# The experts' output sums of the loop on GpSimd and VectorE, with new preference numbers for the instruction order

**Profiler page.** The page is one execution under the profiler, slowest core; times in us unless marked ns, Lnnn a source line. Parts: engine busy times, 40 slices in busy tenths (PEclk is TensorE's granted clock), DMA queues, the critical chain, the costliest instruction groups (busy, mean ns, idle before and its releaser), DMA issues. The chain is left out here.

```text
span 3863.8 us, 69060 instructions
## 1 busy us (share of the span) xinstructions
PE 3493.0 (90%) x19335; PEld 2017.7 (52%) x19335; DVE 2480.1 (64%) x6663; ACT 2053.0 (53%) x5273; POOL 2006.8 (52%) x1884
## 2 busy tenths in 40 slices
PE   4789998999999999999999999999999999998687
PEld 2665655564555656455564645556464555633233
DVE  3423556665757666575766757676675767788773
ACT  4565564655545465554646555464655546444445
POOL 1001346655647555564755556475555647566554
PEclk9879999999999999999999999999999999998889
DMA  5232221211212121121212112121211222100000
GB/s 150 80 120 68 81 83 53 83 50 49 76 54 66 40 82 51 45 77 56 67 40 72 61 40 82 56 66 40 71 62 40 73 66 66 37 1 1 1 3 9
DMA packets 183266, 223.90 MB, mean 58 GB/s; under 512 B 14873, under 2 KB 163738, under 8 KB 166170
## 3 DMA queue, kind: packets, MB, share of 16 engines
q1 hardware_dynamic: 166002, 214.16, 17.2%
q10 hardware_dynamic: 16808, 4.52, 0.5%
HBM read 145.26 MB, written 73.40 MB: 57 GB/s over the span
## 5 line engine op out<-in xcount | busy, mean ns | idle before, releaser
L2358 PE MATMUL bank_X<-FPT,wf 128*128 128x512 f16 x4176 | 1020.5, 389 | 38.6 <-POOL FPT L1760 38.6
L1760 POOL TENSOR_TENSOR FPT<-xs,FPT 128x512 f16<-128x512 f32 x464 | 553.7, 1201 | 418.7 <-ACT FPT L1820 416.3
L2358 PEld LDWEIGHTS bank_X<-FPT,wf 128*128 128x128 f16 x4176 | 387.5, 100 | 533.9 <-issue 149.8
L1911 ACT ACTIVATE L<-L,nmx 128x256 f32<-128x256 f32 (+1 forms) x1024 | 480.7, 471 | 318.7 <-DVE nmx L2202 318.7
L1820 ACT ACTIVATE FPT<-xs 128x512 f16<-128x512 f32 x464 | 291.3, 628 | 608.8 <-DVE xs L2245 608.8
L1775 POOL TENSOR_TENSOR xs<-xs 128x512 f32<-128x512 f32 x324 | 413.1, 1275 | 355.9 <-DVE xs L2256 321.9
L2245 DVE TENSOR_TENSOR xs<-bank_X,f_xT 128x512 f32<-128x512 f32 x464 | 319.9, 690 | 412.3 <-PE bank_X L2483 391.1
L2447 PEld LDWEIGHTS bank_OV<-V,PT 128*128 128x128 f32 x3584 | 452.5, 194 | 40.9 <-issue 20.9
L2447 PE MATMUL bank_OV<-V,PT 128*128 128x64 f32 x3584 | 470.2, 273 | 2.2 <-ACT PT L1820 1.4
L2202 DVE CUSTOM_DVE_ANT_0 L<-bank_S,E 128x256 f32<-128x256 f32 (+1 forms) x1024 | 342.2, 386 | 181.8 <-PE bank_S L2426 138.3
L1820 ACT ACTIVATE PT<-bank_TP 128x512 f32<-128x512 f32 (+1 forms) x512 | 274.8, 537 | 229.0 <-PE bank_TP L2436 227.3
(11 more groups left out here) (308 smaller groups left out, 5542.4 us busy)
## 6 DMA issues: line engine op xcount, KB each, us to landing
E<-bias_scratch SPq DMA_DIRECT2D x128, 1024.0 KB, 4.8
bias_scratch<-G SPq DMA_DIRECT2D x128, 512.0 KB, 4.5
res_a<-in_L_attn_a_X SPq DMA_DIRECT2D x16, 256.0 KB, 2.9
out<-res_z ACTq DMA_DIRECT2D x13, 256.0 KB, 2.3
bias_scratch<-E SPq DMA_DIRECT2D x2, 1024.0 KB, 6.1
V<-in_L_attn_a_Wq SPq DMA_DIRECT2D x1, 512.0 KB, 4.6
V<-in_L_attn_a_Wk SPq DMA_DIRECT2D x1, 512.0 KB, 6.3
V<-in_L_attn_a_Wv SPq DMA_DIRECT2D x1, 512.0 KB, 7.6
```

The source lines that it names most:

```text
L1760: v.tensor_tensor(out=xparts[:, e % 4, 1], in0=xs[:, e % 4], in1=xparts[:, e % 4, 0], op=ALU.subtract).then_inc(lo_pool[g].sem, 1)
L1911: i = v.activation(L[:, u % LOGITS, h, lo:], L[:, u % LOGITS, h, lo:], ACT.Exp, bias=nmx[:, u % LOGITS, h:h + 1], scale=-1.0, accum_out=su ...
L2358: last = mm(to, w(i), xv(j), start=start and n == 0, stop=stop and n == 2)
```

**Starting point.**

| | us |
|---|---|
| median of three runs | 3862.32 |
| lowest, highest | 3852.54, 3872.08 |
| profiled execution | 3865.6 |
| its span | 3863.8 |

**Task.**

```python
x = x + attn_a(layernorm(x), ...)   # 16 heads, causal, window 128, relative bias
x = x + ffn(layernorm(x), ...)
x = x + attn_b(layernorm(x), ...)
x = x + ffn(layernorm(x), ...)

def ffn(hidden_states, sim_matrix, gates, q_proj, k_proj, v_proj, o_proj):   # E = 16 experts
    rw = gating(hidden_states, sim_matrix, gates)
    q = einsum('btc,ech,bte->bth', hidden_states, q_proj, rw)
    k = einsum('btc,ech,bte->bth', hidden_states, k_proj, rw)
    v = einsum('btc,ech,bte->bth', hidden_states, v_proj, rw)
    ao = causal_softmax(q @ k.T * scale) @ v
    return einsum('bth,ehc,bte->btc', ao, o_proj, rw)
```

**Modification.** VectorE does the second and the third addition in the loop's stages F1 and F2 too, under the signals that the last body has; GpSimd keeps the first. Four other things change with it: the gating steps of the next block stand at other places among the `ob` steps (ROUTE_AT), two tables of places (B_AT, TAIL_B) differ, all three tables of preferences that `in_order` uses (for the first bodies, the loop and the last body) hold new numbers, some for the weight steps "W" as well, and the three loads of query, key and value weights count on one semaphore, so that the first conversion waits for all three. The tables are cut to their first lines here.

```diff
@@ -46,7 +46,7 @@
 Q_STEPS = [("Q", "ln"), ("Q", "tr")] + [("Q", "r", g) for g in range(4)] + [("Q", "g", 0, q) for q in range(4)]
 PROLOGUE = [("A", "qk", j) for j in range(2 * HP)] + [("A", "v", t, h) for t in range(NT) for h in range(2)]
 
-B_AT = {7: ('B', 'bp', 1), 15: ('B', 'bp', 2), 19: ('B', 'bp', 3), 28: ('B', 'bo'), 32: ('B', 'br')}
+B_AT = {7: ('B', 'bp', 1), 15: ('B', 'bp', 2), 19: ('B', 'bp', 3), 28: ('B', 'bo'), 31: ('B', 'br')}
 
 
 def b_tile(t):
@@ -125,7 +125,7 @@
     return s + [(f, "tp", NT - 1), (f, "av")]
 
 
-ROUTE_AT = {0: ['ln'], 1: ['sq'], 2: ['tr'], 3: ['gl'], 5: ['ge'], 9: ['gt']}
+ROUTE_AT = {0: ['ln'], 2: ['sq'], 3: ['tr', 'gl', 'ge'], 9: ['gt']}
 
 
 def out_and_route(f, r):
@@ -143,7 +143,7 @@
             + [("R", "bc", "qkv", e) for e in range(AHEAD)])
 
 
-TAIL_B = [0, 6, 16, 30, 37, 38, 42, 54, 61, 71, 81, 84, 88, 92, 97, 102, 114, 118]
+TAIL_B = [0, 6, 16, 30, 37, 37, 42, 54, 61, 71, 81, 84, 88, 92, 97, 101, 111, 118]
 
 
 def tail_first():
@@ -244,7 +244,7 @@
         return [("pe", .47), ("act", .6)]
     if k == "t":
         return [("pe", .45), ("act", .6)] if late else [("pe", .24), ("act", .38)]
-    if k == "ob" and stage in TAIL:
+    if k == "ob":
         adds = [("pool", 1.18)] * (s[3] == 1) + [("dve", .62)] * (s[3] > 1)
         if s[3] == NE // EG - 1:
             adds += [("pool", .73), ("pool", .4), ("pool", .4)]
@@ -388,7 +388,7 @@
         x = (f, "ob", t, q if kind == "add" else NE // EG - 1)
         return x, 2 if kind == "add" else 5
 
-    if s[1] == "ob" and n == 2 and s[3] and s[0] in TAIL:
+    if s[1] == "ob" and n == 2 and s[3]:
         return [((s[0], "ob", s[2], s[3] - 1), 2 if s[3] > 1 else 1)]
     if s[1] == "ob" and n == 1:
         return [ends(s[0], *x) for x in slot_before(*s[2:])]
@@ -426,7 +426,7 @@
         return engine, stage
     if FAMILY[stage] in "BT":
         return engine, "B", k if engine == "dve" else ""
-    if k == "ob" and engine == "dve" and stage in TAIL:
+    if k == "ob" and engine == "dve":
         return engine, FAMILY[stage], "mult" if n == 1 else "add"
     if stage in SECOND:
         return engine, "G", {"pe": k if k in ("pt", "bc", "mm", "sc", "tp", "ob") else "", "dve": "", "act": k, "pool": ""}[engine]
@@ -438,724 +438,809 @@
-PREFER = {'A': 230,
-          'B': 214,
...
+PREFER = {'A': 319,
+          'B': 56,
...
@@ -1446,7 +1531,7 @@
 
         full = {n: BankUses(ctx, nc, f"full_{n}", [s for s in u if s[1] != "o"]) for n, u in USES.items()}
         free = {n: BankUses(ctx, nc, f"free_{n}", u) for n, u in USES.items()}
-        LANDED = ["wq0", "wq1", "wq2", "wr", "wb", "wd", "wc", "wh0", "wh2", "late"]
+        LANDED = ["wq", "wr", "wb", "wd", "wc", "wh0", "wh2", "late"]
         landed = {n: ctx.enter_context(nc.semaphore(f"landed_{n}")) for n in LANDED}
         made = ctx.enter_context(nc.semaphore("made"))
         filled = ctx.enter_context(nc.semaphore("filled"))
@@ -1480,7 +1565,7 @@
         x_hi = {g: signal(f"x_hi_{g}", keys, given=AHEAD * (g == "E")) for g, keys in made_in.items()}
         lo_pool = {g: signal(f"lo_pool_{g}", keys, given=AHEAD * (g == "E")) for g, keys in made_in.items()}
         out_hi = {f: signal(f"out_hi_{f}", ["x"]) for f in F}
-        added_by = {f: {"pool": [1], "dve": [2, 3]} if f in "EG" else {"pool": [1, 2, 3]} for f in F}
+        added_by = {f: {"pool": [1], "dve": [2, 3]} for f in F}
         out_adds = {f: {e: signal(f"out_add_{e}_{f}", [(t, q) for t in range(NT) for q in qs])
                         for e, qs in added_by[f].items()} for f in F}
         out_fold = {f: signal(f"out_fold_{f}", [(t, n) for t in range(NT) for n in range(2)]) for f in F}
@@ -1566,7 +1651,7 @@
         loads = [("wd", sim[:, :], f_sim), ("wd", wdown, b_wdown)]
         loads += [("wd", bdown[:, k:k + 1], b_bdown.rearrange("(p a) -> p a", a=1)) for k in range(3)]
         loads += [("wd", by_head(wup[:, j * C:(j + 1) * C]), up[:, j]) for j in range(2)]
-        loads += [(f"wq{j}", stage_qkv[j], w) for j, w in enumerate((a_wq, a_wk, a_wv))]
+        loads += [("wq", stage_qkv[j], w) for j, w in enumerate((a_wq, a_wk, a_wv))]
         loads += [("wc", bias[:, n * C:(n + 1) * C], one_row(w).to_broadcast([3, C]))
                   for n, w in ((0, b_bq), (3, b_bout), (4, a_bproj))]
         loads += [("wc", bias[k:k + 1, (j + 1) * C:(j + 2) * C].rearrange("p (h d) -> p h d", d=DB), bup[:, j])
@@ -1839,7 +1924,7 @@
             def prepare(s):
 
                 k = s[1]
-                name = "wr" if k == "ws" else k + "".join(map(str, s[2:]))
+                name = "wr" if k == "ws" else k
                 act.wait_ge(landed[name], LANDINGS[name])
                 if k == "wq":
                     copy(wqkv[:, s[2], 0], stage_qkv[s[2]], SPLIT).then_inc(w_done["act"], 1)
@@ -1982,7 +2067,7 @@
             starts(dve, [free[n] for n in ("OV", "X0", "X1", "X3")]
                    + [handed_r, handed_x, handed_y, handed_z]
                    + [d[g] for d in (b_shift, b_sum, b_summed, b_scored, b_att) for g in "BT"]
-                   + [out_adds[f]["dve"] for f in "EG"] + list(stats.values()) + list(normed.values()) + list(squared.values())
+                   + [out_adds[f]["dve"] for f in F] + list(stats.values()) + list(normed.values()) + list(squared.values())
                    + list(gated.values()) + list(routed.values())
                    + list(f_inv.values()) + list(dve_chain.values()))
 
```

More of the change, by code:

```diff
@@ L437, in lane @@
     return engine, stage in "QA", "" if engine == "pool" else k
-PREFER = {'A': 230,
-          'B': 214,
[L443 to L659, removed]
-          ('pool', 'v'): -97,
-          ('pool', 'vt'): -147}
@@ new lines @@
+PREFER = {'A': 319,
+          'B': 56,
+          'B1': 54,
+          'B2': -152,
+          'B3': 37,
+          'E1': -102,
+          'E2': -5,
+          'F1': -333,
+          'F2': -75,
+          'G1': 133,
+          'G2': 51,
+          'Q': 191,
+          'R': 52,
+          'R2': -132,
+          'W': 199,
+          'av': -104,
+          'bc': 724,
+          'bp': 189,
+          'bq': -1272,
+          'br': -109,
+          'bv': 576,
+          'bx': 427,
+          'g': 618,
+          'ge': -60,
+          'gt': -179,
+          'ln': -112,
+          'o': 189,
+          'ob': -154,
+          'pp': 29,
+          'pt': 60,
+          'qk': -605,
+          'qkve': -84,
+          'r': -49,
+          's': -125,
+          'sc': -103,
+          'sq': -149,
+          'ss': 190,
+          't': 705,
+          'tp': 861,
+          'tr': -1175,
+          'v': -60,
+          'vt': 264,
+          'wb': -67,
+          'wc': 123,
+          'wd': 30,
+          'wl': -255,
+          'wn': -154,
+          'wq': 63,
+          'wr': 38,
+          'ws': 132,
+          ('act', 'A'): 189,
+          ('act', 'B'): 184,
+          ('act', 'B1'): -7,
+          ('act', 'B3'): 178,
+          ('act', 'E1'): 58,
+          ('act', 'E2'): 8,
+          ('act', 'E3'): -20,
+          ('act', 'F1'): 161,
+          ('act', 'F2'): 413,
+          ('act', 'G1'): -28,
+          ('act', 'G2'): -1,
+          ('act', 'G3'): 84,
+          ('act', 'Q'): -13,
+          ('act', 'R'): 113,
+          ('act', 'R2'): 2,
+          ('act', 'W'): -57,
+          ('act', 'av'): 285,
+          ('act', 'bc'): -49,
+          ('act', 'bo'): -268,
+          ('act', 'bp'): -10,
+          ('act', 'bq'): 105,
+          ('act', 'bv'): -5,
+          ('act', 'bx'): -6,
+          ('act', 'g'): 133,
+          ('act', 'ge'): 215,
+          ('act', 'gl'): 45,
+          ('act', 'gt'): 52,
+          ('act', 'ln'): -10,
+          ('act', 'mm'): -50,
+          ('act', 'o'): 29,
+          ('act', 'ob'): 16,
+          ('act', 'pp'): -2,
+          ('act', 'pt'): 321,
+          ('act', 'qkve'): -18,
+          ('act', 'r'): 5,
+          ('act', 's'): 18,
+          ('act', 'sc'): 753,
+          ('act', 'ss'): 55,
+          ('act', 't'): 112,
+          ('act', 'tp'): 140,
+          ('act', 'tr'): 60,
+          ('act', 'v'): -96,
+          ('act', 'vt'): 100,
+          ('act', 'wb'): 9,
+          ('act', 'wc'): -52,
+          ('act', 'wd'): -30,
+          ('act', 'wh'): 113,
+          ('act', 'wl'): 11,
+          ('act', 'wm'): -98,
+          ('act', 'wq'): -2,
+          ('act', 'wr'): -10,
+          ('act', 'ws'): -242,
+          ('dve', 'A'): -56,
+          ('dve', 'B'): -69,
+          ('dve', 'B1'): 12,
+          ('dve', 'B2'): -7,
+          ('dve', 'B3'): -42,
+          ('dve', 'E1'): -81,
+          ('dve', 'E2'): 24,
+          ('dve', 'E3'): 43,
+          ('dve', 'F1'): -164,
+          ('dve', 'F2'): -77,
+          ('dve', 'G1'): 25,
+          ('dve', 'G2'): -12,
+          ('dve', 'G3'): -59,
+          ('dve', 'Q'): -230,
+          ('dve', 'R'): -13,
+          ('dve', 'R2'): 84,
+          ('dve', 'W'): 13,
+          ('dve', 'av'): 25,
+          ('dve', 'bc'): -72,
+          ('dve', 'bo'): 70,
```

(146 more changed lines are left out.)

1026 lines of the change are left out of this document (532 added, 494 removed).

**Outcome.** Change in run time: +2.3%.

The changed kernel takes 3946.89 us (median of four runs, 3944.96 to 3964.39); the kernel before, 3859.57 us in the same set of runs. The ratio is 1.0233 with a 95% interval of 1.0193 to 1.0273: it is slower by about 87 us.

A forecast was written before the change was run, and what follows sets the result against it. TensorE was taken to bound the loop, with only 167 us idle to win. Terms: -25 us body-end wait, +5 VectorE's additions, -5 order, 1 or 2 semaphore; sum about -24 us, giving 3838 us, range 3800 to 3874.

The forecast's parts named there:

- the wait at the end of a body: TensorE's wait before the next block's first products: 1.5 to 2.5 us less per body, 12.5 times 2 is 25 us.
- the additions on VectorE: In the loop: about 11 us a body more for VectorE, lengthening short waits for its results, +5 us.
- the changed order: Elsewhere in the kernel: the new instruction order may win or lose some us, taken as -5.
- TensorE bounds the loop, and its 167 us of idle time is all that can be won: In the loop: TensorE busy 2613.12 of 2780 us; only the idle rest, some 13 us a body, can be won.
- The wait of 3.4 us at the end of each body is the end of the chain of output sums: At the body's end: F2's last sums on GpSimd hold slots the next broadcasts need; 37.7 us in 11 waits.
- The sums themselves get shorter, by about 1.2 us: Each chain of two additions: 0.69 us each on VectorE against 1.27 on GpSimd, less a handoff between engines.
- The strongest way to the other side: VectorE's additions delay passes TensorE needs, body-end wait stays: about 3900 us; slower by over 0.5% had chance 0.14.
- a doubled wait for the broadcasts: In the loop: TensorE's 38.8 us wait for the broadcast's multiplied slot on VectorE doubles.
- the three causes named for 3900 us: Additions queued ahead of score and broadcast passes, the 38.8 us wait doubling, and the body-end wait staying.
- the broadcasts' chain: At the body's end: first broadcasts pass VectorE, ScalarE and GpSimd before TensorE's next products; may set the wait, not the sums.
- VectorE's share rises from 68% to 73%: In the loop: 16 x 0.69 = 11 us of additions a body raise VectorE's busy share to about 73%.
- The joined semaphore of the weight loads: At the weight loads: sharing one semaphore may cost 1 or 2 us once.

**Why the prediction was wrong.**

The main cause of the 87 us is the new order of the instructions, which came with the new tables. The kernel is slower in it whichever engine adds: 3946.9 us in place of 3901.5 us where VectorE does the two additions, and 4002.1 us in place of 3859.6 us where GpSimd does all three. The additions on VectorE cost 42 us in the old order (3901.5 us) and save 55 us in the new one. So the 87 us are 42 us for the additions and 45 us for the order if the additions are moved first, and 142 us for the order less 55 us for the additions if they are moved last.

In the profiled runs, with the additions moved first, a body of the loop grows from 226.3 to 228.5 us by the additions and to 232.1 us by the order: 27 us and 43 us over 12 bodies. What follows the loop, where VectorE had added all along, took 492 to 493 us in the three kernels with the old tables and 505 to 510 us in the five with the new ones; this part of the order's cost is 12 us here. The first four bodies took 15 us more with the additions alone and 19 us less again with the new order, but they vary by 5 us between three kernels with the same instructions in them, and part of the 15 us is such chance.

The terms of the prediction came out so: the wait at the end of a body was to give 25 us and gave nothing, the additions on VectorE were to cost 5 us and cost 42, and the changed order was to give 5 us and cost 45.

- *TensorE bounds the loop, and its 167 us of idle time is all that can be won.* The first half held. Of the second, 37.7 us were the loop's own branch, which came out no shorter in any kernel profiled here, and busy time was no constant: for the same matmuls it grew by 3.4 us a body, more than idle time did (2.5 us), as the time at 1.2 GHz went from 9.9 to 16.8 us. The Trainium skill says on the page "TensorE: Matmul & The Clock Gate", in the section "A second HAM failure mode: psum-queue depth-cycling", that frequent small idle gaps between groups of matmuls are enough to make the clock go back and forth. The traces agree in part: with the old order and the additions on VectorE, the granted clock was 0.64 and 0.51 in the 4 us after a new wait of 0.79 us, but this came in eight of eleven bodies, and in the other three, with the same wait, it did not.
- *The wait of 3.4 us at the end of each body is the end of the chain of output sums, and shorter sums take 1.5 to 2.5 us off it.* This step failed. The wait was 37.7 us in eleven bodies before and 38.0 us after, and 38.7 us with the old order and VectorE's additions. It is TensorE's branch back to the start of the loop, 3.46 us in the median before and 3.71 us after. At the end of the twelfth body, where the branch leads out of the loop and takes 0.08 us, TensorE does the same products without a wait. The profile named GpSimd as the releaser since the last of its low parts, which count on the same semaphore, ended last, but the part that the first product needs had ended 4.9 us before it began.
- *The sums themselves get shorter, by about 1.2 us.* They did, by 0.7 us: in a body's last tile, 4.3 us from the end of the last multiplication on VectorE to the residual on GpSimd became 3.6 us (2229.37 to 2233.69, and 2266.27 to 2269.88). But TensorE had other work in that time before, and in the new order it has not.
- *The changed order may win or lose some us, taken as -5.* This is the step that failed by the most, and the -5 us had no reason beside it: the order cost 45 us with VectorE's additions in it. Most of the loop's part sits at one place: the second attention's output projection (2.3 us of TensorE) had filled the time in which the last sums end. With it moved back there and all else as changed, the kernel took 3914.5 us, 32 us less.
- *VectorE's additions cost +5 us through short waits.* The direction was right, the size was not: with the order held fixed it was 42 us between the medians (the 95% interval is 0.7 to 1.4% of the time), 27 us of them in the loop of the profiled run. Nearly all of the loop's part is clock: idle time rose by 0.2 us a body and busy time by 2.0 us, with additions queued ahead of the pass over the scores.
- *The strongest way to the other side* named additions queued ahead of the score and broadcast passes, a doubled wait for the broadcasts and an unchanged wait at the body's end, at about 3900 us. The queue ahead of the score passes and the unchanged wait came about. The wait for the broadcasts grew from 30.3 to 55.2 us in eleven bodies, but by the new order: with the additions alone on VectorE it was 29.0 us. That this kernel, with the old order kept, took 3901.5 us is in part luck, as one of the three causes named for 3900 us was missing, and the wait at the body's end stays for another reason than the broadcasts' chain.
- *VectorE's share rises from 68% to 73%.* It stayed near 67% in the same 2780 us of the loop: the additions are about 11 us a body, but VectorE's whole busy time grew by 3.9 us.

What stays open: which of the new order's other moves make up the rest of the loop's 3.6 us after the projection's 2.9 us, what in the last body costs 12 us, and what decides whether the clock falls after a short wait. Swapping one addition in front of the folds on GpSimd gave 1.1 us a body and left the time at 1.2 GHz as it was. The joined semaphore of the weight loads, forecast at 1 or 2 us, was never changed alone.

**What to carry to other kernels.**

When a planner's tables change together with the division of work, read the diff as two changes and price them apart: hold the planned order of the bounding engine and move only the work, then the other way round. Before counting a wait as won, look whether the engine has other work to put in its place after the change, and whether the wait has one length whatever its named releaser does. A wait that comes once in each body but the last is a sign of the loop itself: look at the time of the sequencer's branch. On a TensorE that is 94% busy, as here, a stretch at the lower clock that follows short waits can cost more than the waits themselves.

**What the runs showed of the hardware.**

- At the lower clock f32 and f16 products suffer alike: 16 f32 products of the projection took 3.78 us in place of 2.05 us, and nine f16 products of 128x512 took 4.02 us right after the loop's branch in place of 2.12 us at the full clock later in the same body:

```profile
2288.65 2.12 PE L2443 MATMUL bank_X<-FPT,wf 128*128 128x512 f16 x9
```

- The way back to the start of the loop costs the engines unequal times. From its branch to its first instruction of the next body, TensorE took 3.5 us in the median of before, VectorE 3.1 us, ScalarE 2.8 us, GpSimd 2.6 us and SyncE 0.2 us. In the changed kernel it was 0.25 us on GpSimd and 3.8 us on TensorE.
- VectorE's passes get shorter when GpSimd has fewer of its own. With the order held and the additions moved, VectorE took on 11 us a body and its busy time rose by 4.6 us only: VectorE's groups in eleven bodies of before, and then of that run:

```profile
L2068 DVE TENSOR_TENSOR gt<-gt,g 128x64 f32<-128x64 f32 x132 | 45.5, 345 | 4.5
```

```profile
L2077 DVE TENSOR_TENSOR gt<-gt,g 128x64 f32<-128x64 f32 x132 | 29.6, 225 | 4.5
```

- The other side of it: an addition of 0.68 us on VectorE took 2.09 us beside a multiplication on GpSimd. Two lines of after's timeline:

```profile
2139.79 2.33 POOL L1685 TENSOR_TENSOR W<-qkr 128x1024 f32<-128x1024 f32 x1
...
2140.58 2.09 DVE L2153 TENSOR_TENSOR xs<-xs 128x512 f32<-128x512 f32 x1
```

  It ends 0.55 us after GpSimd's multiplication. The Trainium skill's page "SBUF — State Buffer", section "SBUF: two separate sides", says that a VectorE operation with two inputs in SBUF and a GpSimd operation that reads SBUF share one pair of ports, and that the later one waits for the whole instruction of the other. These lines agree: an addition of 0.68 us that had all of its work left when GpSimd's ended would have ended 0.68 us after it.
- The first body varies from run to run with the same instructions in it: the second load stood at 169.55 us in the changed kernel and at 178.84 us with its additions given back to GpSimd, though no such addition is in the first body. The last stretch of TensorE at the lower clock in the first 120 us ended at 93 us in one and at 115 us in the other. The comparisons of bodies above leave this part out.
